# Input projections of eight token tiles grouped in pairs

### What does this kernel compute?

```
x: (2, 2048, 1024) float32
a = layernorm(x)                      # over the 1024 columns
h = a @ Win.T + bin                   # 1024 -> 128: the projection that the change touches
for each of 4 layers:
    y = silu(layernorm(h)); y = sconv(y)    # a decaying complex recurrence along the tokens
    h = h + y * sc_lin
    h = h + silu(layernorm(h) @ W1.T + b1) @ W2.T + b2      # 128 -> 512 -> 128
x = x + layernorm(h) @ Wout.T + bout
W = (unpacked nibbles - 8) * scales + w_ortho               # 1024 x 1024
return x + layernorm(x) @ W.T
```

### Which lines change?

The single-tile form is kept for tiles 8 and 9 alone. Tiles 10 to 17 are projected in pairs of 256 columns: 10 and 11 at the end of slot 3, 12 and 13 at the end of slot 5, 14 and 15 at the end of slot 7, and 16 and 17 early in slot 10 by `win_of`, where tile 17 stood alone. Slots 2, 4, 6 and 8 end without a projection. `win_out` follows with one instruction of 256 columns for each pair.

```
     def win_behind(n):

-        return fronts_of(n)[0] if 0 < n < MID else None
+        if not 0 < n < MID:
+            return None
+        f = fronts_of(n)[0]
+        return f if win_tiles(f) == 1 else f - 1 if f % 2 == 1 else None

     def win_tiles(f):

-        return 1 if TILES_PER_CHUNK <= f < TILES_PER_CHUNK + BACK else 2
+        return 1 if TILES_PER_CHUNK <= f < TILES_PER_CHUNK + 2 else 2
```

### Where does the old version spend its time?

The page is one execution under the profiler, slowest core; times in us unless marked ns, Lnnn a source line. Parts: engine busy times, 40 slices in busy tenths (PEclk is TensorE's granted clock), DMA queues, the critical chain, the costliest instruction groups (busy, mean ns, idle before and its releaser), DMA issues.

```text
span 857.3 us, 12552 instructions
## 1 busy us (share of the span) xinstructions
PE 821.1 (96%) x4058; PEld 644.1 (75%) x4058; DVE 669.2 (78%) x1357; ACT 487.2 (57%) x867; POOL 376.3 (44%) x534
## 2 busy tenths in 40 slices
PE   5789898998999999999999999999999999999998
PEld 5756555666778787877888788877777777888886
DVE  6888899899697989888797978777888886544441
ACT  6567776776566666675566655566555555311211
POOL 5888896655344444354444444232222223221210
PEclk9989999999999999999999999999999999999999
DMA  9312221320222202221222201111111111122121
GB/s 329 140 50 92 69 87 61 111 86 14 75 75 75 73 25 75 74 75 50 74 75 74 74 1 50 50 50 50 49 50 50 50 50 50 66 82 99 50 74 49
DMA packets 18709, 61.12 MB, mean 71 GB/s; under 512 B 1939, under 2 KB 3030, under 8 KB 18646
## 3 DMA queue, kind: packets, MB, share of 16 engines
q1 hardware_dynamic: 18596, 60.32, 20.1%
q10 hardware_dynamic: 50, 0.01, 0.0%
HBM read 43.55 MB, written 16.78 MB: 70 GB/s over the span
## 4 chain that ended last, share of the span: by engine, by line
PE 80%; DVE 7%; POOL 4%; ACT 4%; issue 4%; DMA 0%; POOLq 0%; DVEq 0%; ACTq 0%
PE bank L1310 15%; PE bank L1312 15%; PE bank L1311 15%; PE bank L1304 5%; PE bank L1377 3%; PE bank L1286 3%; PE bank L1489 3%; PE bank L1297 3%; PE bank L1530 3%; PE bank L1483 3%; PE bank L1484 3%; PE bank L1527 2%; PE bank L1528 2%; PE bank L1534 2%; ACT normed L647 2%
## 5 line engine op out<-in xcount | busy, mean ns | idle before, releaser
L1310 PE MATMUL bank<-w_hi,x_hi 128*128 128x512 f32 x508 | 210.8, 415 | 0.0
L1312 PE MATMUL bank<-w_hi,x_lo 128*128 128x512 f32 x508 | 201.2, 396 | 0.0
L1311 PE MATMUL bank<-w_lo,x_hi 128*128 128x512 f32 x508 | 200.6, 395 | 0.0
L488 POOL TENSOR_TENSOR rstd<-var,minus_half 128x4 f32<-128x4 f32 x72 | 78.0, 1083 | 161.3 <-DVE var L998 158.9
L1006 DVE TENSOR_TENSOR xr<-bank,xr 128x512 f32<-128x512 f32 x128 | 86.3, 689 | 76.5 <-PE bank L1312 76.5
L471 POOL TENSOR_TENSOR rstd_w<-var_w,minus_half 128x1 f32<-128x1 f32 x64 | 50.5, 790 | 203.2 <-DVE var_w L981 202.6
L647 ACT ACTIVATE normed<-bank,shift,rstd 128x128 f32<-128x128 f32 x288 | 107.6, 466 | 14.3 <-POOL shift L491 13.7
L1312 PEld LDWEIGHTS bank<-w_hi,x_lo 128*128 128x128 f32 x508 | 95.7, 188 | 23.3
L638 ACT ACTIVATE xhat<-xr,shift_w,rstd_w 128x1024 f32<-128x1024 f32 x32 | 39.8, 1244 | 127.5 <-POOL shift_w L475 127.5
L1311 PEld LDWEIGHTS bank<-w_lo,x_hi 128*128 128x128 f32 x508 | 96.0, 189 | 18.5
L1310 PEld LDWEIGHTS bank<-w_hi,x_hi 128*128 128x128 f32 x508 | 95.7, 188 | 18.3
(11 more groups left out here) (153 smaller groups left out, 1615.9 us busy)
## 6 DMA issues: line engine op xcount, KB each, us to landing
xr<-in_L_attn_x_dram SPq DMA_DIRECT2D x32, 512.0 KB, 4.1
out_dram<-xr SPq DMA_DIRECT2D x32, 512.0 KB, 2.9
xin<-in_L_attn_x_dram SPq DMA_DIRECT2D x24, 512.0 KB, 3.2
x_first<-in_L_attn_x_dram SPq DMA_DIRECT2D x8, 512.0 KB, 6.1
xr<-in_L_ffn_w_ortho_dram SPq DMA_DIRECT2D x8, 512.0 KB, 3.5
xr<-n_L_ffn_base_packed_dram SPq DMA_DIRECT2D x8, 256.0 KB, 4.0
W_nat<-in_L_attn_W_dram SPq DMA_DIRECT2D x1, 1024.0 KB, 9.2
z<-in_L_attn_Win_dram SPq DMA_DIRECT2D x1, 512.0 KB, 7.6
```

What stands on the lines that cost most here:

```text
L488: nc.gpsimd.tensor_tensor(rstd[:, i, :], var[:, i, :], minus_half[:, :], ALU.pow).then_inc(rstd_ready[i], 1)
L1310: mm(ps, hi, w_h, start=first, stop=False)
L1311: mm(ps, hi, w_l, start=False, stop=False)
L1312: return mm(ps, lo, w_h, start=False, stop=last)
```

### How fast was the old version?

| | |
|---|---|
| median of 3 runs | 859.26 us (858.43 to 859.5) |
| the profiled execution's own time | 859.1 us |
| span of its profile | 857.3 us |
| PE (TensorE matmul) busy | 821.1 us, 96% |
| PEld (TensorE weight load) busy | 644.1 us, 75% |
| DVE (VectorE) busy | 669.2 us, 78% |
| ACT (ScalarE) busy | 487.2 us, 57% |
| POOL (GpSimd) busy | 376.3 us, 44% |

### What was predicted before the run?

The prediction took a serial chain to bound slots 1 to 9 and TensorE from slot 10 on; 0.8 + 1.67, about 2.4 us, taken as 2.2 for small losses in VectorE waits, gave 861.4 us, range 859.7 to 863.0.

### Did it help?

About level: a run takes 0.28% more time than it did.

The changed kernel takes 861.65 us (median of 7 runs, 860.72 to 862.51) against 859.26 us before (7 runs, 858.32 to 859.88). The ratio is 1.0028, with a 95% interval of 1.0019 to 1.0038: slower by 0.28%. The profiled execution after took 861.01 us, 1.9 us more than the 859.1 us of the one before.

A forecast was written before the change was run, and what follows sets the result against it.

The forecast's parts named there:

- this term: Slot 10: a pair replaces one tile where TensorE hardly waits, adding 3.62 - 1.95 = 1.67 us.
- Pairing saves TensorE next to nothing: All pairs: busy 3.62 us against 1.95 us for one tile, nearly twice, so work is only moved.
- The even slots give nothing back: Even slots: in slot 8 TensorE already waits 0.29 us for a normed tile; without the projection it only waits longer.
- The longer projection hides in slots 5 and 7: Ends of slots 5 and 7: mostly hidden; in slot 5 it ends about 137.2 us, ScalarE's normed tiles at 137.94.
- The step that failed: slot 3: End of slot 3: a pair ends near 105.7 us, after ScalarE's 105.28, so its next step starts some 0.8 us late.
- the second term: The 0.8 us delay from the pair at the end of slot 3, running on through y, the scan and h.
- The rival of the forecast: Emptier even slots change where TensorE runs slow, saving 1 to 2 us: about 859.4 us; within 0.2% had chance 0.28.

### Why the direction and the time came out as forecast, and where the reasoning missed

The kernel works in slots, one after the other. At a slot's end TensorE waits for tiles that ScalarE normalises, and up to slot 8 an input projection stands in that wait.

**The main cause: one more tile in a slot where TensorE has nothing to spare.** In slot 10 a pair of tiles stands where a single one stood. From its start to the next MLP product the changed kernel takes 6.26 us and the kernel before 4.59, which is 1.67 us more. After 210 us TensorE waits only 1.2 us in all, before and after, so nothing takes the 1.67 us up. With this pair alone put into the kernel before, it takes 860.57 us against 858.91, a ratio of 1.0019 (1.0011 to 1.0028); with it alone taken back out of the changed kernel the ratio is 1.0009 (1.0000 to 1.0018). The forecast took just this term, 3.62 - 1.95 = 1.67 us of busy time, and it was right in size and place.

**Pairing saves TensorE next to nothing, as forecast.** Eight fp32 products of 256 columns are followed by the next product after 3.27 us, eight of 128 columns after 1.70: 1.92 times, so a pair saves 0.13 us. The Trainium skill, TensorE: Matmul & The Clock Gate, section "Back-to-back issue gap", puts the isolated gap at 262 cycles for 256 columns and 134 for 128, a ratio of 1.96 as an estimate for this case. The 1.92 of the trace is near it. Nothing here shows a gain from fewer weight loads either: the busy sums of both TensorE rows stayed within 1 us.

**The even slots give nothing back: right, and not the whole of it.** Without its projection, the end of slot 8 only waits longer for ScalarE's normed tile (0.29 us before, 2.08 us after). What the forecast left out is what follows such a wait. Behind the emptied ends of slots 2, 4 and 8 the granted clock is at 0.50, 1.2 GHz, from about 85 to 92, 120 to 126 and 185 to 188 us, where before it was 1.00. With spare products in these ends the half clock is gone from all three.

**The longer projection hides in slots 5 and 7: right.** With 256 columns at their ends and nothing emptied, these slots took 16.83 and 15.15 us, against 16.80 and 15.13 us with 128.

**The step that failed: slot 3.** The forecast put 0.8 us on the pair at the end of slot 3, because a single tile there took 2.43 us and left ScalarE's eight normed tiles too little room to hide a pair. (Its own figures, 105.7 us and half a microsecond of transposes against 105.28 us, give nearer 0.9.) The doubled projection hides there: with 256 columns at the ends of slots 3, 5 and 7 and nothing emptied, the kernel took 858.22 us against 858.91, a ratio of 1.0001 (0.9992 to 1.0010), and ScalarE's next step in slot 3 followed its normed tiles without delay. The slot itself took 17.96 us, against 17.82 us with 128 columns in the kernel in which only tiles 16 and 17 were paired. The 2.43 us came from the half clock that stood at 100 to 102 us in the execution read. With only tiles 16 and 17 paired, half clock stood at 100 to 103 us, and the same single tile took 3.14 us; with three even ends emptied the clock was full there, and it took 1.95. So the length is the clock's, and a pair is not slowed on top of it. In the trace after, the pair starts at 100.97 us at full clock, 0.67 us earlier than the single tile did, and the step that was to be 0.8 us late starts at 105.06 against 105.12 us.

**What stands in its place.** The medians leave some 0.8 us beyond slot 10. With the pairs of slots 3, 5 and 7 alone the cost is 0.09% with an interval from 0.00 to 0.18%; with the even ends filled by spare products the whole change costs 0.19% instead of 0.28%. Both point to the emptied ends and the clock behind them. The mean granted clock of a whole execution was 0.982 to 0.985 in all seven runs of the changed kernel and 0.989 to 0.994 in all ten with the spare products. In one trace of each, the emptied ends and the half clock behind them cost 0.37 us in slot 3 and 0.27 us in slots 8 and 9. With 256 columns at the ends of slots 3, 5 and 7 the kernel took 859.54 us with slots 2, 4 and 6 emptied and 858.22 us with all even ends filled, though here too the intervals overlap. That emptied ends can cost much more is shown: with three projections left out altogether, so less work and no pair anywhere, the kernel took 861.03 us against 858.70, a ratio of 1.0027 (1.0017 to 1.0037). That the same mechanism makes up the whole 0.8 us of the change is likely but not settled, as the intervals of the times overlap.

The profiles of before and after do not show these 0.8 us between them. They are level at the start of slot 8 (170.01 and 169.99 us) and 0.27 us apart in slot 10 (209.03 and 209.30 us). The one before was held up by a half-clock stretch of its own in slot 3: four transposes of `h` from 99.10 us on took 1.04 us, and ScalarE's normed tiles began 3.28 us after their start. In the changed kernel these were 0.66 and 2.58 us.

So the total, forecast at 861.4 us and measured at 861.65, agreed with the sum of 1.67 and 0.8 us partly by luck: the second term had about the right size for a wrong reason.

**The rival of the forecast**, that emptier even slots change the clock and save 1 to 2 us, had the right object and the wrong sign: the half clock at 100 us was gone in the trace after, but it came behind the emptied ends instead, and for longer.

### What carries over to other kernels?

A filler that hides in the shadow of a serial chain costs nothing there; moved to a stretch in which its engine never waits, it costs its full busy time (here 1.67 us for one tile), whatever it takes away from the shadow. Before longer instructions are counted as a saving, compare the distance to the next instruction's start: twice the columns took 1.92 times as long. And work that only fills a wait of TensorE may be keeping its clock up, so look at the granted clock behind each gap before emptying it, and don't read a duration from a single half-clock stretch as the cost of that place.

### What did the runs show of the hardware that was not expected?

Leaving work out made the kernel slower: with three projections less, about 5 us of TensorE time at the 1.70 us from one's start to the next product, it took 2.3 us more. TensorE waited some 1.65 us for the first normed tile at the end of slots 2, 4 and 6 in place of working, and its mean granted clock from 62 to 210 us was 0.92 against 0.98 before.

What a half-clock stretch costs depends on where it falls. The changed kernel had one from about 120 to 126 us around the start of slot 5, and the slot took 16.82 us against 16.83 at full clock: before, TensorE waited 1.6 us for VectorE's `h` in that slot, and this wait is gone after. In slot 7, four traces with the half clock at 154 to 157 us took 15.8 to 16.2 us, those of before (16.20) and after (16.10) among them; the two without it (tiles 16 and 17 alone paired; odd ends doubled) took 15.13 and 15.15, so there it costs 0.7 to 1.1 us.

The Trainium skill, TensorE: Matmul & The Clock Gate, section "A second HAM failure mode: psum-queue depth-cycling", tells of a kernel in which frequent short idle times between groups of products let the clock swing between its two levels. The traces here agree in kind: the idle times just before the low stretches behind emptied ends are short, 1.65 to 2.08 us, and the clock swings between 1.00 and 0.50. Such a wait is not needed just ahead of a low stretch, though: the one from 154 to 157 us in the kernel before follows 20 us in which no wait of TensorE is longer than 0.34 us. Nor do filled even ends keep the clock up everywhere: the kernel with doubled odd ends and filled even ones also showed half clock near 65, 89 and 123 us.
